# Graph attention layer on 8 cores: SyncE's branch and the store of row tile 6

**Profile.** One profiled execution on the slowest core, in us unless ns is written; L12 is line 12 of the kernel. 1 busy time (PEld: TensorE's weight loads), 2 busy tenths in 40 slices (PEclk: granted clock), 3 DMA queues, 4 the chain that ended last, 5 costly groups with the idle time before them and its releaser, 6 DMA issues.

```text
span 220.7 us, 4150 instructions; the slowest of 8 cores (218.5 to 220.7 us)
## 1 busy us (share of the span) xinstructions
PE 209.0 (95%) x1596; PEld 202.4 (92%) x1596; DVE 198.1 (90%) x320; ACT 177.7 (81%) x230; POOL 5.0 (2%) x18
## 2 busy tenths in 40 slices
PE   8999999999999999999999999999999999999910
PEld 7778889999999999999999999999999999999910
DVE  0578989999999999999999999999999999996850
ACT  2378899998979797979899897999999994735550
POOL 1000000000000000000000000000000000001140
PEclk9999999999999999999999999999999999999995
DMA  5999999999987766758685968679910000000211
GB/s 120 299 324 346 296 374 338 293 348 345 328 251 250 195 260 220 214 218 247 195 266 193 256 224 254 218 211 273 312 70 0 0 3 0 0 3 0 98 51 51
DMA packets 8790, 43.81 MB, mean 199 GB/s; under 512 B 960, under 2 KB 2240, under 8 KB 4800
## 3 DMA queue, kind: packets, MB, share of 16 engines
q1 hardware_dynamic: 8768, 43.52, 61.9%
HBM read 42.47 MB, written 1.05 MB: 197 GB/s over the span
## 4 chain that ended last, share of the span: by engine, by line
PE 89%; DVE 2%; ACT 0%; POOL 0%; issue 0%; POOLq 0%
PE acc L821 26%; PE acc L813 25%; PE acc L814 25%; PE acc L795 10%; PE acc L187 1%; PE acc L198 1%; PE acc L199 1%; PE acc L200 1%; DVE stats L230 0%; DVE y L248 0%; DVE weights L667 0%; DVE y L224 0%; POOLq L462 0%; POOL rstd L262 0%; ACT gates L476 0%
## 5 line engine op out<-in xcount | busy, mean ns | idle before, releaser
L813 PE MATMUL acc<-Vx_hi,P_hi 128*128 128x258 f32 x464 | 112.8, 283 | 0.0
L814 PE MATMUL acc<-Vx_lo,P_hi 128*128 128x258 f32 x464 | 112.5, 282 | 0.0
L813 PEld LDWEIGHTS acc<-Vx_hi,P_hi 128*128 128x128 f32 x464 | 87.9, 189 | 0.0
L814 PEld LDWEIGHTS acc<-Vx_lo,P_hi 128*128 128x128 f32 x464 | 87.6, 189 | 0.0
L667 DVE SCALAR_TENSOR_TENSOR weights<-R_row,X,gates 128x1024 f32<-128x1024 f32 (+1 forms) x72 | 78.3, 1130 | 2.6 <-ACT gates L476 1.4
L676 DVE TENSOR_TENSOR P_lo<-weights,P_hi 128x2048 fp32r<-128x2048 f32 (+1 forms) x30 | 66.4, 2212 | 0.9 <-ACT P_hi L517 0.9
L517 ACT CAST P_hi<-weights 128x2048 fp32r<-128x2048 f32 (+1 forms) x30 | 55.5, 1851 | 14.2 <-DVE weights L667 14.2
L821 PE MATMUL acc<-Vx_hi,P_lo 128*128 128x258 f32 x464 | 62.7, 286 | 0.0
L476 ACT ACTIVATE gates<-adj_in 128x2048 uint8<-128x2048 int32 (+2 forms) x40 | 62.0, 1561 | 0.0
L821 PEld LDWEIGHTS acc<-Vx_hi,P_lo 128*128 128x128 f32 x464 | 58.0, 189 | 1.5 <-DVE P_lo L676 0.6
L496 ACT ACTIVATE Vx<-x_in,Vx 128x256 f32<-128x256 f32 x56 | 25.2, 500 | 0.4
(11 more groups left out here) (70 smaller groups left out, 90.7 us busy)
## 6 DMA issues: line engine op xcount, KB each, us to landing
adj_in<-adjT SPq DMA_DIRECT2D x31, 1024.0 KB, 7.5
x_in<-x SPq DMA_DIRECT2D x14, 512.0 KB, 8.7
x_res<-x SPq DMA_DIRECT2D x2, 512.0 KB, 7.3
out<-y SPq DMA_DIRECT2D x8, 128.0 KB, 2.7
adj_in<-adjT SPq DMA_DIRECT2D x2, 256.0 KB, 6.3
adj_in<-adjT SPq DMA_DIRECT2D x1, 512.0 KB, 8.0
w_in<-Wr SPq DMA_DIRECT2D x1, 258.0 KB, 3.2
wT_in<-WT SPq DMA_DIRECT2D x1, 256.0 KB, 12.9
```

Source lines behind the costliest of these rows:

```text
L813: nc.tensor.matmul(m.acc[:, v, 0:WC], weight, Vx_hi[:, g % WR, place, :], start=False, stop=False)
L814: nc.tensor.matmul(m.acc[:, v, 0:WC], weight, Vx_lo[:, g % WR, place, :], start=False, stop=False)
```

**Timings so far.**

| what | before |
|---|---|
| time, median of 3 executions | 221.4 us (221.02 to 222.07) |
| time of the profiled execution | 222.44 us |
| its span, slowest core (core 0) | 220.7 us |
| spans of the 8 cores | 218.5 to 220.7 us |
| mean granted TensorE clock, by core | 0.985 to 0.989 |
| TensorE busy | 209.0 us (95%) |
| VectorE busy | 198.1 us (90%) |
| ScalarE busy | 177.7 us (81%) |
| GpSimd busy | 5.0 us (2%) |

**Reference program.**

```python
def _L0_gnn_ref(X, A, W, r):
    Wh = X @ W.T                                # X 8192x256, W 256x256
    s_i, s_j = Wh @ r[:256, 0], Wh @ r[256:, 0]
    e = s_i[:, None] + s_j[None, :]
    e = jnp.where(e >= 0, e, 0.2 * e)
    e = jnp.where(A == 0, -jnp.inf, e)          # A 8192x8192, int32
    return jax.nn.gelu(jax.nn.softmax(e, axis=1) @ Wh, approximate=False)

def reference(x, adj, L0_gnn_W, L0_gnn_r):
    return _layernorm(x + _L0_gnn_ref(x, adj, L0_gnn_W, L0_gnn_r), axis=-1)
```

**Change tried.** SyncE reads the flag ahead of the stores of the last three row tiles, and branches right behind the issue of the last one; only behind the branch does it wait until all stores have landed. The store of row tile 6 is issued by ScalarE, on ScalarE's own DMA queue, behind the instruction that scales the tile. In SyncE's general part a group of the adjacency is loaded by one transfer in place of four (except the first of each pass), which makes that part shorter; the waits of VectorE for these loads are counted accordingly. `stored` is the function that waits for the stores of the fast part.

```diff
+    def act_store(self, act, out):
+        act.wait_ge(self.act_out, self.by_act.index(self.act_stores) + 1)
+        act.dma_start(out[bass.ts(self.act_stores, P), :], self.m.y[:, self.act_stores, :]).then_inc(self.stored, 16)
+
-    def on_sync(self, sp, out):
-        for v in range(self.c.NV):
+    def on_sync(self, sp, out, tiles=None):
+        for v in tiles or range(self.c.NV):
+            if v == self.act_stores:
+                continue
...
-            fin.on_sync(sp, out)
+            fin.on_sync(sp, out, range(NV - 3))
+            sp.wait_ge(flagged, 1)
+            flag = sp.value_load(m.taken[0:1, 0:1], min_val=0, max_val=1)
+            fin.on_sync(sp, out, range(NV - 3, NV))
+            return flag
         def on_sync_stored(sp):
             sp.wait_ge(fin.stored, 16 * NV)
-            sp.drain().then_inc(done, 1)
...
             for v in fin.by_act:
                 fin.act_scale(act, v)
+            fin.act_store(act, out)
             act.drain().then_inc(done, 1)
...
-        def branch(eng, body, in_between=None, ahead=None):
+        def branch(eng, body, ahead=None):
             eng.wait_ge(flagged, 1)
             flag = eng.value_load(m.taken[0:1, 0:1], min_val=0, max_val=1)
-            if in_between:
-                in_between(eng)
...
+        def loaded(q):
+
+            return sum(64 if p % NG == 0 else 16 for p in range(q % 2, q + 1, 2))
+
+        def on_sync(sp, flag):
...
                     if q >= 2:
                         sp.wait_ge(A_used, q - 1)
-                    for t, (h, tiles, piece) in enumerate(c.first_group(adjT)):
-                        if q % NG:
-                            sp.dma_start(A[:, q % 2, t], adj_g[q % NG][:, t]).then_inc(A_loaded[q % 2], 16)
-                        else:
-                            sp.dma_start(A[:, q % 2, tiles, bass.ts(h, HALF)], piece).then_inc(A_loaded[q % 2], 16)
+                    if q % NG:
+                        sp.dma_start(A[:, q % 2], adj_g[q % NG]).then_inc(A_loaded[q % 2], 16)
+                        continue
+                    for h, tiles, piece in c.first_group(adjT):
+                        sp.dma_start(A[:, q % 2, tiles, bass.ts(h, HALF)], piece).then_inc(A_loaded[q % 2], 16)
                 fin.on_sync(sp, out)
                 sp.wait_ge(fin.stored, 16 * NV)
-            branch(sp, body, in_between=stored)
+
+
+            with sp.If(flag == 0):
+                stored(sp)
+                sp.drain().then_inc(done, 1)
+                sp.wait_ge(done, 5)
+                body()
+            stored(sp)
+            sp.drain()
...
         @block.sync
         def _(sp):
-            fast[0](sp)
-            general[0](sp)
+            general[0](sp, fast[0](sp))
```

More of the change, by code:

```diff
@@ L90, with __init__ @@
     SLOTS = 4
-    def __init__(self, nc, sem, shared, c, name, by_act=(), by_parts=()):
+    def __init__(self, nc, sem, shared, c, name, by_act=(), by_parts=(), act_stores=None):
         self.nc, self.c, self.m, self.by_act = nc, c, shared, by_act
         self.by_parts = by_parts
+        self.act_stores = act_stores
         self.BATCHES = [(0, c.NV // 2)] + [(v, v + 1) for v in range(c.NV // 2, c.NV)]
@@ L370, in fast_part @@
         fitted, voted, flagged = sem("fit_step"), sem("votes_counted"), sem("flag_ready")
-        fin = Finish(nc, sem, m, c, "", by_act=(NV - 3, NV - 2), by_parts=range(NV - 2))
+        fin = Finish(nc, sem, m, c, "", by_act=(NV - 3, NV - 2), by_parts=range(NV - 2), act_stores=NV - 2)
         x_g = x.rearrange("(g p t) f -> g p t f", p=P, t=GT)
@@ L931, in branch @@
             nc.switch_bb(past)
-        def on_sync(sp):
+        def loaded(q):
+            return sum(64 if p % NG == 0 else 16 for p in range(q % 2, q + 1, 2))
+        def on_sync(sp, flag):
             def body():
@@ L992, in body @@
                 for g in range(NG):
-                    dve.wait_ge(A_loaded[g % 2], 64 * (g // 2 + 1))
+                    dve.wait_ge(A_loaded[g % 2], loaded(g))
                     link(nc.vector.tensor_scalar(edge[:], A[:, g % 2], 0.0, 2 * FAR, ALU.not_equal, ALU.mult))
@@ L1024, in mask @@
                     dve.wait_ge(exped, g + 1)
-                    dve.wait_ge(A_loaded[q % 2], 64 * (q // 2 + 1))
+                    dve.wait_ge(A_loaded[q % 2], loaded(q))
                     link(nc.vector.scalar_tensor_tensor(out=e, in0=A[:, q % 2], scalar=0.0, in1=e,
```

**After the run.** New time over old: 0.987, so faster.

| | before | changed |
|---|---|---|
| time, median | 221.74 us (221.02 to 222.08, 4 executions) | 218.75 us (218.58 to 218.91, 4 executions) |
| ratio to before | | 0.987, 95% interval 0.984 to 0.9899 |
| spans of the 8 cores, profiled execution | 218.5 to 220.7 us | 215.8 to 217.1 us |
| TensorE, VectorE, ScalarE busy | 209.0, 198.1, 177.7 us | 208.5, 198.1, 177.8 us |

The change takes 3.0 us off, and none of it lies in the work of the engines: their busy times are the same within 0.5 us. On the page of the changed kernel only the DMA queues have a new line, ScalarE's queue q10, which carries one store (part 3: packets, MB, share of 16 engines).

What follows compares the result with a forecast made beforehand. TensorE's products and the last norms bound it to 213 us; SyncE's order the last 7.5. Store at 213.65 plus 3.1 flight and 0.3 barrier ends near 217.0; with 2.9 us taken off the slowest core, 218.5 us, range 217.2 to 220.4.

Steps and rivals of the forecast that it cites:

- the larger term: End of SyncE's queue: the branch's 2.6 us after the last landing run under the last store's flight instead.
- the branch costs its 2.6 us wherever it stands: SyncE's end: branch issued by 214.05 us still takes 2.6 us, ending at 216.7, before the store lands at 216.75 us.
- The flight of the last store: Tile 7's store, issue to landing: 3.1 us as before, from 213.65 to 216.75 us.
- The store of tile 6 on ScalarE: Closing stores: tile 6's slow issue leaves SyncE, so tile 7's store leaves at about 213.65 us, 1.05 us earlier.
- What was added costs nothing: SyncE's flag read fits between 210.17 and 212.27 us; ScalarE's issue and branch end by about 216 us.
- The way to the other side: ScalarE's unused queue delivers its store 8 us after issue, at 221.4 us; kernel takes 222.6 us; chance of slower 0.03.

**Why the prediction was right, and where it wasn't.**

The kernel was predicted at 218.5 us within 217.2 to 220.4 and took 218.75, 3.0 us less than before, against 2.9 forecast. The size and the place, the end of SyncE's queue, are right. The mechanism behind the larger term is not the one that it gave, and that the number is so close is partly luck.

**The main cause of the gain** is that SyncE's jump over its general part, which is not executed with these inputs, became cheap, because that part became shorter (62 transfers in place of 152). In the kernel before, the jump stood behind the landing of the last store, and 2.5 to 2.7 us passed from the branch instruction to the barrier. 2.1 us of that are not the branch: they go with one more load of instructions, a DMA packet of 0.01 MB on the instruction queue q14 between the branch (217.9 us on core 0) and the barrier (220.4 us), which is there only if the part jumped over is long. With the part shortened and nothing else changed, the packet was gone, the stretch was 0.4 to 0.5 us on all cores and the kernel took 219.62 us against 222.1, 2.5 of the 3.0 us (ratio 0.9898, 95% interval 0.9862 to 0.9934).

**The step that failed: the branch costs its 2.6 us wherever it stands, and these end under the flight of the store.** The prediction put the branch's 2.6 us between the issue and the landing and took no account of the shorter part. In the changed kernel there are no 2.6 us to hide: on core 0 only 1.4 us lie between branch and landing, and SyncE still stands at the barrier 0.1 us later. With the order alone changed (the branch ahead of the wait for the stores), and the part as long as before, the hiding does happen but is incomplete: SyncE reached its drain at 217.4 us on core 0, at least 1.0 us behind the landing, and the kernel took 220.42 us against 221.94, so 1.5 us of the forecast 2.6. The prediction had both ends meet, 216.7 for the branch and 216.75 for the store, by using the longest landing of before, 3.1 us. Against that, the branch with stores in flight took 2.8 to 3.3 us by core, and the stores of that kernel's core 0 landed in at most 2.7.

**The flight of the last store was mis-sized as well** (the time from its issue to its landing). The prediction let it take 3.1 us again and had core 0 end at 217.0 us. In the changed kernel it left at 213.63 us as forecast, landed 2.1 us later, and the core ended at 216.0 us. On the slowest core it left at 214.06 us and took 2.8 us.

**The ways to the gain are not to be added.** By the medians, the short part alone gave 2.5 us, the order alone 1.5, and ScalarE's store alone 0.6 (0.3 by the ratio). The sum would be 4.6 us, and together they gave 3.0. The short part and the order pay for the same 2.1 us. The changed kernel put back to the long part still took only 219.57 us, 2.5 us less than before (0.9897 of before, against 0.987): with order and ScalarE's store in place the part's length is worth some 0.6 us by the ratios, and their intervals overlap. With the short part and the order, but all stores on SyncE, it was 219.35 us, 0.3 us below the short part alone by the medians and nothing by the ratios (0.9899 and 0.9898), so what the order adds to the short part is not shown by the times. In the traces, landing to barrier is 0.6 us with the short part alone and 0.1 us with both. That forecast and result agree within 0.3 us is because either of two causes would have given most of it.

**The store of tile 6 on ScalarE: right.** The forecast was that tile 7's store leaves 1.05 us earlier on core 0, and less on the others. Before, it left 1.09 us behind its data there, 0.81 and 0.60 us on two more cores, and 0.15 to 0.16 us on the other five. In the changed kernel it was 0.03 us on each. One reading was off a little: the issue of 1.32 us is that of an earlier store, at 206.4 us; tile 6's took 1.27. Since the slowest core counts, this is worth the late core only. With this store moved and nothing else changed, the time went from 222.1 to 221.51 us, with an interval of the ratio of 0.9971 to 1.0004, so a gain is likely but not shown by the times. It also fits the spread: 0.3 us over 4 executions of the changed kernel, and 1.7 us over 6 of the same kernel with all stores on SyncE.

**What was added costs nothing: right.** SyncE read the flag from 210.2 us, was done at 210.9 us on core 0, and waited until 212.28 us for the next store's data. ScalarE reached the barrier at 215.6 us on the slowest core, 1.3 us ahead of SyncE.

**The way to the other side did not happen.** It was that the first store on ScalarE's own queue lands only some 8 us after its issue. That figure was an assumption: no store of 128 KB in these traces took over 3.8 us. On the slowest core ScalarE's store was issued in 0.38 us and landed 2.0 us after its issue (2.3 at most over the eight cores):

```profile
L174 ACTq DMA_DIRECT2D out<-y x1: 382/382/382, 213.8 to 213.8; - x1
...
DMA to landing us min/median/max: 2.0/2.0/2.0
```

The mean granted clock of TensorE rose from 0.985 to 0.989 before to 0.991 to 0.997. That is no cause. On core 0 of the kernel before, TensorE's queue stood at the barrier from 212.2 us on. The granted clock was 1.00 (2.4 GHz) up to 214 us, 0.70 on average to 214.5 us and 0.50 (1.2 GHz) from there to the end. So the clock fell when TensorE had nothing left to do, and the shorter end weighs less in the mean.

**What to carry to other kernels.**

Put the branches and other control work of a queue under the flight of its last transfer, and look first at whether the branch is expensive at all: here a taken branch of 45 ns followed by some 2.5 us of nothing went with one more load of instructions, and making the skipped code shorter, though it never runs, removed it outright. When a change has two parts that attack the same stall, run each alone before saying which one paid. Moving the issue of one of two closing stores to another engine's queue takes the delay off the latest core. Here that was seen in the traces and the spread, and not clearly in the median.

**What the runs showed of the hardware that was not expected.**

- The price of a jump is a step in the length of what it jumps over. Parts with 62 and 92 transfers cost 0.4 to 0.5 us from branch to barrier, a part with 152 cost 2.5 to 2.7 us, on all eight cores. Where between 92 and 152 the step lies wasn't tried, and no run tells the length itself from the place at which the target then comes to lie. ScalarE needed 0.2 us for its own jump in the kernel before (branch 214.2, barrier 214.4 us). In the long case there is one more packet on the instruction queue q14. The Trainium skill, page "Runtime: NRT & Kernel Launch", section "Instruction fetch mechanics", says that instructions are fetched ahead in sequence, and that a taken branch to a target outside the loaded window has to wait until the target has been fetched by DMA. The trace agrees with that, and prices such a wait at 2.1 us here.
- TensorE and VectorE jump over general parts of their own. In both kernels their branches carry a hint that is given ahead (`branch_hint` in the code), and on core 0 of the kernel before they needed 0.5 and 0.7 us from branch to barrier (VectorE: branch 214.6, barrier 215.3 us). SyncE's branch has no hint. No run gave it one, so whether that alone would have removed the 2.1 us stays open.
- With stores in flight and the long part the jump took 2.6 to 3.3 us to the barrier rather than 2.5 to 2.7. That the packet had to share the DMA engines with the stores would explain it, but this is argued and no run isolated it.
- Issues of like stores took 0.33 to 1.5 us on one queue in one kernel. Which one is slow differed from core to core and between executions. What makes it slow stays open.
